# Two attention blocks: all probabilities normalised as they are split, with the low halves moved from GpSimd to VectorE

## What was changed

- Layer 0 now does what layer 1 did. After each exponential VectorE takes the reciprocal of the row sum and scales it by PSC; ScalarE's high half is written with that scale, and VectorE writes the low half as one multiply and subtract.
- ScalarE runs each exponential ahead of the high half of the unit before it, in both layers.
- The spread inverses on TensorE are gone, as are the copy of them and the staging of the product. VectorE splits the attention straight from PSUM into high and low halves with the constant factor 1/PSC, and the projection waits on VectorE's evacuation.
- GpSimd makes the high and the low half of the norm chunks. It no longer splits probabilities or attention.

```diff
@@ TensorE: pv0_piece
-                    pe.wait_ge(inv0_done, INV0_NO[(b, 2 * q + 1)] + 1)
                     bank_free(piece)
                     out = bank(piece)
-                    for i, tile in enumerate(order):
-                        for head in range(2):
-                            rows = slice(head * CH, head * CH + CH)
-                            spread_inverse(out[rows, (2 + i) * P:(3 + i) * P], row_cols(0, 2 * q + tile).start + head, CH)
@@ TensorE: proj_piece
-                        pe.wait_ge(att_lo, PV0_NO[("pv0", b, PAIRS * QUARTERS - QUARTERS + 2 * half + 1)] + 1)
+                        pe.wait_ge(evacuated, EVAC_NO[("pv0", b, PAIRS * QUARTERS - QUARTERS + 2 * half + 1)] + 1)
@@ ScalarE
-                def split_hi(k, layer, u):
-                    act.wait_ge(exp_done, k + 1)
+                def split_hi(k):
+                    act.wait_ge(inv_done, 2 * k + 2)
                     if k >= BOTH_SLOTS:
                         act.wait_ge(turned[k % BOTH_SLOTS], k // BOTH_SLOTS * DMA_INC)
...
+                    nc.scalar.activation(probs_hi[k % BOTH_SLOTS], probs32[k % P32_SLOTS], ACT.Copy,
+                                         scale=row_inv[:, row_col(k)]).then_inc(hi_done, 1)
...
                 for b, s in ALL_SLOTS:
+                    if (b, s) in UNIT_NO:
+                        exponentials(UNIT_NO[(b, s)], unit_at(b, s)[0])
                     back = earlier(b, s, 1)
-                    if back in UNIT_NO and unit_at(*back)[0] == 0:
-                        split_hi(UNIT_NO[back], *unit_at(*back))
-                    if (b, s) in UNIT_NO:
-                        exponentials(UNIT_NO[(b, s)], *unit_at(b, s))
-                    if back in UNIT_NO and unit_at(*back)[0] == 1:
-                        split_hi(UNIT_NO[back], *unit_at(*back))
+                    if back in UNIT_NO:
+                        split_hi(UNIT_NO[back])
@@ VectorE
+                def invert_sum(k):
+                    dve.wait_ge(exp_done, k + 1)
+                    col = row_col(k)
+                    v.reciprocal(row_inv[:, col], row_sum[:, col]).then_inc(inv_done, 1)
+                    dve.wait_ge(inv_done, 2 * k + 1)
+                    v.tensor_scalar(row_inv[:, col], row_inv[:, col], PSC, None, ALU.mult).then_inc(inv_done, 1)
+
+                def split_lo(k):
                     dve.wait_ge(hi_done, k + 1)
+                    v.scalar_tensor_tensor(probs_lo[k % BOTH_SLOTS], probs32[k % P32_SLOTS], row_inv[:, row_col(k)],
+                                           probs_hi[k % BOTH_SLOTS], ALU.mult, ALU.subtract).then_inc(lo_done, 1)
...
                 def att_of_pv0(piece):
...
-                    v.tensor_copy(nrm, out[:, 2 * P:4 * P]).then_inc(nrm_copied, 1)
-                    dve.wait_ge(nrm_copied, n + 1)
-                    for cols, home in att_homes(piece, 0):
-                        v.tensor_tensor(home, out[:, cols], nrm[:, cols], ALU.mult)
-                    if n >= 2:
-                        dve.wait_ge(att_lo, n - 1)
-                    v.tensor_tensor(pvs0[:, n % 2, :], out[:, 0:2 * P], nrm, ALU.mult).then_inc(evacuated, 1)
+                    for cols, hi in att_homes(piece, 0):
+                        last = v.tensor_scalar(hi, out[:, cols], 1.0 / PSC, None, ALU.mult)
+                    last.then_inc(att_hi, 1)
+                    dve.wait_ge(att_hi, PV0_NO[piece] + 1)
+                    for (cols, hi), (_, lo) in zip(att_homes(piece, 0), att_homes(piece, 1)):
+                        last = v.scalar_tensor_tensor(lo, out[:, cols], 1.0 / PSC, hi, ALU.mult, ALU.subtract)
+                    last.then_inc(evacuated, 1)
...
                     if (b, s) in UNIT_NO:
                         row_max(UNIT_NO[(b, s)])
                         row_bias(UNIT_NO[(b, s)], unit_at(b, s)[0])
+                    if earlier(b, s, 1) in UNIT_NO:
+                        invert_sum(UNIT_NO[earlier(b, s, 1)])
+                    if earlier(b, s, 2) in UNIT_NO:
+                        split_lo(UNIT_NO[earlier(b, s, 2)])
                     for piece in PIECES_AT.get(earlier(b, s, 1), ()):
                         if piece in RESID_NO:
                             residual0(piece)
-                    if has_l1(b):
-                        z_his(1, b - 1, Z1_AT.get(s - 1, ()))
-                    if has_next(b):
-                        z_his(0, b + 1, Z0_AT.get(s - 1, ()))
@@ GpSimd
-                def split_lo(k):
-                    pool.wait_ge(hi_done, k + 1)
-                    g.tensor_tensor(probs_lo[k % BOTH_SLOTS], probs32[k % P32_SLOTS], probs_hi[k % BOTH_SLOTS],
-                                    ALU.subtract).then_inc(lo0_done, 1)
...
+                        pool.wait_ge(z32_done, n + 1)
+                        g.tensor_copy(hi, zst[:, n % 2, :]).then_inc(z_hi, 1)
                         pool.wait_ge(z_hi, n + 1)
+                        g.tensor_tensor(lo, zst[:, n % 2, :], hi, ALU.subtract).then_inc(z_lo, 1)
```

More of the change, by code:

```diff
@@ L205, in unit_no @@
     return UNIT_NO[UNIT_SLOT[(layer, b, u)]]
[L210 to L218, removed]
 def tile_slots(d):
@@ L250 @@
 BOTH_SLOTS = 4
+ROW_COLS = 4
 RING0, RING1 = 3, 2
@@ L280, in build @@
         zstbuf = sb("z_staging", 2 * HALF)
-        pvsbuf = sb("pv_staging", 4 * P)
-        nrmbuf = sb("norm_staging", 2 * P)
         cst = sb("ident_gavg", 2 * P)
@@ L305, in build @@
         zst = zstbuf[:, :].rearrange("p (k t) -> p k t", k=2)
-        pvs0 = pvsbuf[:, :].rearrange("p (k t) -> p k t", k=2)
-        nrm = nrmbuf[:, :]
         w_qk = f16(wcurbuf[:, 0:1024]).rearrange("p (s c n o) -> p s c n o", s=2, c=CT, n=2)
@@ L350, in build @@
         exp_bias = small[:, 148:151]
-        row_sum = small[:, 152:164]
-        row_inv = small[:, 164:176]
+        row_sum = small[:, 152:152 + ROW_COLS]
+        row_inv = small[:, 164:164 + ROW_COLS]
         gn_stats = sb("gn_stats", CT * 12)
@@ L589, in build @@
         scores_done, neg_max_done, bias_done = sem("scores_done"), sem("neg_max_done"), sem("bias_done")
-        exp_done, inv0_done, inv1_done = sem("exp_done"), sem("inv0_done"), sem("inv1_done")
-        hi_done, lo0_done, lo1_done = sem("hi_done"), sem("lo0_done"), sem("lo1_done")
+        exp_done, inv_done = sem("exp_done"), sem("inv_done")
+        hi_done, lo_done = sem("hi_done"), sem("lo_done")
         turned = [sem(f"turned_{i}") for i in range(BOTH_SLOTS)]
@@ L596, in build @@
         proj_scaled, resid_done = sem("proj_scaled"), sem("resid_done")
-        nrm_copied, att_lo = sem("nrm_copied"), sem("att_lo")
-        y_scaled = sem("y_scaled")
+        att_hi, y_scaled = sem("att_hi"), sem("y_scaled")
         gn_in, gn_chain = sem("gn_in"), sem("gn_chain")
@@ L602, in build @@
         z32_done, z_hi, z_lo = sem("z32_done"), sem("z_hi"), sem("z_lo")
[L604 to L609, removed]
         def bank(piece):
@@ L615, in cols_of, with row_col @@
             return slice(half * HALF, half * HALF + HALF)
[L617 to L621, removed]
+        def row_col(k):
+            return slice(k % ROW_COLS, k % ROW_COLS + 1)
         def split_home(piece, s):
@@ L665, in turn @@
                             before = (1, b - 1, u - RING1 + TT)
-                    wait_lo(sp, k)
+                    sp.wait_ge(lo_done, k + 1)
                     if before in UNIT_SLOT:
@@ L819, in wait_turned @@
                     pe.wait_ge(turned[k % BOTH_SLOTS], (k // BOTH_SLOTS + 1) * DMA_INC)
-                def spread_inverse(out, col, rows):
-                    return nc.tensor.matmul(out, row_inv[:, col:col + 1].broadcast_to([P, rows]), ident,
-                                            start=True, stop=True)
                 def pv0_piece(piece):
@@ L940, in _, with exponentials @@
             def _(act):
-                def exponentials(k, layer, u):
-                    col = row_cols(0, u // 2).start + u % 2 if layer == 0 else row_cols(1, u).start
+                def exponentials(k, layer):
                     act.wait_ge(bias_done, k + 1)
                     if k >= P32_SLOTS:
-                        wait_lo(act, k - P32_SLOTS)
+                        act.wait_ge(lo_done, k - P32_SLOTS + 1)
                     nc.scalar.activation(probs32[k % P32_SLOTS],
@@ L949, in exponentials @@
                                          scale=exp_scale[:, layer:layer + 1],
-                                         accum_out=row_sum[:, col:col + 1]).then_inc(exp_done, 1)
-                def split_hi(k, layer, u):
-                    act.wait_ge(exp_done, k + 1)
+                                         accum_out=row_sum[:, row_col(k)]).then_inc(exp_done, 1)
+                def split_hi(k):
+                    act.wait_ge(inv_done, 2 * k + 2)
                     if k >= BOTH_SLOTS:
                         act.wait_ge(turned[k % BOTH_SLOTS], k // BOTH_SLOTS * DMA_INC)
[L956 to L961, removed]
```

(37 more changed lines are left out.)

## What the kernel has to compute

```python
# layer 0, eight heads
w = jnp.einsum('bct,bcs->bts', q * scale, k * scale)
w = jax.nn.softmax(w.astype(jnp.float32), axis=-1).astype(qkv.dtype)
a = jnp.einsum('bts,bcs->bct', w, v)
h = a.reshape(B, C, H, W)
h = jnp.einsum('oc,bchw->bohw', proj_w, h) + proj_b[None, :, None, None]
return x + h
...
# layer 1, one head, on the result of layer 0
scores = jnp.einsum('bci,bcj->bij', q, k) * scale
attn = jax.nn.softmax(scores, axis=-1)
out = jnp.einsum('bcj,bij->bci', v, attn).reshape(b, c, h, w)
out = conv1x1(out, proj_w, proj_b)
return x + out
```

## Where the time went without the edit

| engine | busy us | share of the span |
|---|---|---|
| PE (TensorE) | 2637.0 | 92% |
| PEld (weight loads) | 1640.1 | 57% |
| DVE (VectorE) | 1495.0 | 52% |
| ACT (ScalarE) | 1817.6 | 63% |
| POOL (GpSimd) | 1724.6 | 60% |

### One profiled run, no edit

How to read it: one execution, slowest core, us unless ns; L and a number is a source line. 1 busy time by engine, 2 the same in 40 slices (tenths; PEclk the granted TensorE clock), 3 DMA queues, 4 the chain that set the end, 5 groups by cost and what they waited for, 6 DMA issues and landing times.

```text
span 2878.9 us, 60943 instructions
## 1 busy us (share of the span) xinstructions
PE 2637.0 (92%) x25216; PEld 1640.1 (57%) x25216; DVE 1495.0 (52%) x2848; ACT 1817.6 (63%) x2576; POOL 1724.6 (60%) x1236
## 2 busy tenths in 40 slices
PE   8487699989999999998999899999999989999888
PEld 6354455566646665565546665466555656467546
DVE  4244554465645565455644556455654556445524
ACT  1286777666776567755686557756676657766341
POOL 0276778655685558646695557755686466855330
PEclk8598899999999999999999999999999999999999
DMA  6189896778867897877877788687978789768703
GB/s 196 55 156 167 162 196 143 149 142 171 175 140 145 149 182 141 162 148 155 180 140 139 156 163 169 139 160 135 191 137 157 140 173 176 143 127 140 171 15 74
DMA packets 1328517, 429.12 MB, mean 149 GB/s; under 512 B 1252336, under 2 KB 1301616, under 8 KB 1324784
## 3 DMA queue, kind: packets, MB, share of 16 engines
q1 hardware_dynamic: 1328240, 425.22, 74.7%
HBM read 100.06 MB, written 23.07 MB: 43 GB/s over the span
## 4 chain that ended last, share of the span: by engine, by line
PE 71%; POOL 9%; DMA 5%; DVE 5%; ACT 4%; issue 3%; SPq 0%; ACTq 0%
PE work L771 40%; PE work L847 12%; PE scores L800 9%; PE scores L771 8%; DMA probs_t<-probs_hl 5%; POOL probs_hl L1205 4%; PE work L822 2%; POOL nat L1210 2%; ACT probs L946 2%; DVE small L1033 1%; DVE work L1082 1%; POOL x_z L1241 1%; ACT probs_hl L960 1%; ACT staging L977 1%; DVE x_z L1086 1%
## 5 line engine op out<-in xcount | busy, mean ns | idle before, releaser
L1205 POOL TENSOR_TENSOR probs_hl<-probs,probs_hl 128x1024 f16<-128x1024 f32 x512 | 1096.1, 2148 | 51.9 <-ACT probs_hl L960 51.1
L1033 DVE TENSOR_REDUCE small<-scores 128x1 f32<-128x1024 f32 x576 | 700.5, 1216 | 687.3 <-PE scores L800 402.6
L946 ACT ACTIVATE probs<-scores,small 128x1024 f32<-128x1024 f32 x576 | 688.7, 1196 | 559.4 <-DVE small L1038 544.6
L960 ACT ACTIVATE probs_hl<-probs 128x1024 f16<-128x1024 f32 x512 | 535.5, 1046 | 17.8 <-DMA probs_t<-probs_hl 13.8
L1216 POOL TENSOR_TENSOR att_u<-pv_staging,att_u 128x256 f16<-128x256 f32 (+1 forms) x171 | 92.0, 549 | 576.5 <-DVE pv_staging L1074 571.4
L847 PE MATMUL work<-probs_t,nat 128*64 128x256 f16 x6144 | 380.4, 283 | 58.9 <-DMA probs_t<-probs_hl 58.9
L800 PE MATMUL scores<-nat 64*128 64x512 f16 x3072 | 386.8, 386 | 47.4 <-ACT probs L946 47.1
L771 PE MATMUL work<-z,wqkv_pair 128*128 128x512 f16 x1536 | 373.2, 398 | 59.3 <-POOL z L1241 28.5
L847 PEld LDWEIGHTS work<-probs_t,nat 128*64 128x64 f16 x6144 | 356.1, 115 | 65.3 <-DMA probs_t<-probs_hl 44.9
L771 PE MATMUL work<-probs_t,att_u 128*128 128x128 f16 x6144 | 354.3, 219 | 2.4 <-DMA probs_t<-probs_hl 2.4
L771 PEld LDWEIGHTS work<-probs_t,att_u 128*128 128x128 f16 x6144 | 344.1, 98 | 15.5 <-issue 11.5
(11 more groups left out here) (118 smaller groups left out, 2492.8 us busy)
## 6 DMA issues: line engine op xcount, KB each, us to landing
wide<-w_wide SPq DMA_DIRECT2D x23, 1024.0 KB, 6.3
wide<-x SPq DMA_DIRECT2D x21, 1024.0 KB, 6.1
wqkv_pair<-w_pairs SPq DMA_DIRECT2D x32, 512.0 KB, 4.6
y<-x_z SPq DMA_DIRECT2D x32, 512.0 KB, 4.9
probs_t<-probs_hl SPq DMA_TRANSPOSE x576, 4.5
wqkv_pair<-w_pairs SPq DMA_DIRECT2D x32, 256.0 KB, 3.8
z_staging<-x SPq DMA_DIRECT2D x32, 256.0 KB, 3.7
att_u<-x SPq DMA_DIRECT2D x16, 512.0 KB, 5.1
```

Of the source, the lines that this page charges most:

```text
L946: nc.scalar.activation(probs32[k % P32_SLOTS], scores[:, k % BANKS0, :, :].rearrange("p a t -> p (a t)"), ACT.Exp, bias=exp_bias[:, k % BA ...
L960: nc.scalar.activation(probs_hi[k % BOTH_SLOTS], probs32[k % P32_SLOTS], ACT.Copy, scale=scale)\
L1033: v.tensor_reduce(neg_max[:, k % BANKS0:k % BANKS0 + 1], scores[:, k % BANKS0, :, :], AX.XY, ALU.max, negate=True).then_inc(neg_max_done, 1)
L1205: g.tensor_tensor(probs_lo[k % BOTH_SLOTS], probs32[k % P32_SLOTS], probs_hi[k % BOTH_SLOTS], ALU.subtract).then_inc(lo0_done, 1)
```

## Timing with the edit

Run time went up by 2.0%.

The changed kernel takes 2945.81 us (2942.58 to 2954.79) against 2889.16 us before. The ratio is 1.0203, with a 95% interval of 1.0174 to 1.0231: it is slower by 57 us. The forecast was 2850 us, faster.

What follows compares the result with a forecast made beforehand. TensorE, busy for 92% of the span, was taken to bound the kernel. 2889 - 63 (spread inverses) - 15 (GpSimd's relief) + 40 (VectorE's queue) = 2851 us; predicted 2850 us, between 2790 and 2920 us.

Steps and rivals of the forecast that it cites:

- TensorE's saving: On TensorE ahead of the 128 layer-0 second products: dropping four spread inverses gives back 0.49 us each, 63 us in all.
- GpSimd's relief: GpSimd falls to about 700 us, splits queue less, and TensorE's 59 us of waits for transposed probabilities shrink by 15 us.
- VectorE's queue: Row maximum queues behind a low half on VectorE, delaying exponentials and score banks: 5 us in each of 8 periods, 40 us.
- VectorE goes to 2130 us: VectorE's busy time rises from 1495 to about 2130 us, 75% of the span and some 80% in the middle.
- It shows as longer waits for exponentials: The 40 us allowed for VectorE's queue appear as growth of TensorE's 47 us of waits for exponentials.
- The way to the other side: In-order VectorE falls behind in most of each period, waits grow 15 us a period: about 2930 us; slower had chance 0.22.

## Review

### Why the prediction was wrong

**The main cause.** The change moves layer 0's work on probabilities into VectorE's one in-order queue, and that queue, not TensorE, then sets the pace in part of every period. From slot 62 to slot 12 of the next period, where residuals are added too (the dense stretch), VectorE's busy share rose from 63% to 78%, its share of the chain that ended last from 9% to 44%, and the stretch grew from 94.0 to 105.5 us; the other slots shrank from 239.5 to 234.9 us. Moving the low halves alone made it 99.5 us, and taking the spread inverses off TensorE as well left it at 99.7 us: TensorE's work hardly counts there any more. Moving the low halves back to GpSimd in the changed kernel (with the multiplication left out) took the whole kernel from 2946 to 2900 us.

**A chain of runs that accounts for the 57 us.** Each is given as its difference to the kernel before in its own session, and each step is the difference of neighbours.

| kernel | to before | step |
|---|---|---|
| spreads gone | -46 | -46 |
| and low halves on VectorE | +26 | +72 |
| and norm high halves off VectorE, attention split straight from PSUM, no inverses at all in layer 0 | -2 | -28 |
| and inverses and scalings on VectorE | +42.5 | +45 |
| and the exponential ahead of a scaled high half: the changed kernel | +57 | +14 |

A step's size depends on what stands before it. The low halves' move alone, with the spreads still there, costs 26 us, not 72. The third step holds three things and the last one three as well (the order, the scaling, the wait for the inverse), and they were not taken apart. Against this chain the forecast missed by 95 us: 17 on TensorE's saving (46 instead of 63), 15 on GpSimd's relief, 49 on VectorE's queue (89 instead of 40) and 14 on ScalarE's new order, which had no term. The queue is the largest.

**TensorE gives back 0.49 us per second product, 63 us in all, on the path.** This step failed. The work went, but not all of the time: alone the removal gave 46 us, and waits for transposed probabilities grew by 23 us. With the low halves already on VectorE it gave 1 to 7 us (2916 to 2909 us, but 26.3 and 25.6 us above the kernel before of each session), and nothing in the dense stretch. Per period the removal alone had shortened the dense stretch by 1.7 us and the rest by 3.8; with the low halves on VectorE it lengthened the one by 0.2 and shortened the other by 1.1. TensorE then waits longer for the same probabilities: 97.7 us for transposes where it had been 63.3. A lower granted clock (0.957 against 0.962) can have hidden up to 14 us of this saving over the whole span (an estimate: span times one minus the clock, 125 and 111 us). A saving on the busiest engine and a load on the next one were added as if independent.

**VectorE goes to 2130 us; a low half costs 1.34 us, an inverse 0.31.** The durations were right: 1.35 and 0.31 us were measured. The total came to 2065.8 us. The changes of the groups (low halves +690, inverses +118, norm casts -119, evacuation of the product -51) add up to 2133 us. The page is below that, since it counts once where operations overlap, as the row maximum's scaling of 0.21 us and the reciprocal that starts 0.13 us after it do: the durations in the trace add up to 175 us more than the busy time in the changed kernel, and to 105 us more in the kernel before.

**The queue costs 5 us in each of 8 periods, 40 us.** The right engine and the right slots, but mis-sized by more than half. Low halves (+72) and inverses (+45), less what left VectorE (-28), come to 89 us. Two things were missed. The allowance rested mainly on an excess of VectorE's work over TensorE's, 41 us against 34 in slots 0 to 9, and no row showed the 34. In the traces these ten slots took 43.6 us before, with TensorE busy for 43.4 us, and 47.0 us after, with VectorE busy for 38.8 us (means of six periods). VectorE has no excess of work there; an operation at the head of its queue delays what stands behind it. Putting the residual ahead of the low half and the inverse, with the same work, gave back 15 us. And the inverses cost much for their size: 122 us of them cost 45 us, where the 690 us of low halves cost 72. That each inverse also waits for its exponential, ahead of the low half and the residual, is a likely reason that was not tested alone; these waits came to 33.7 us in the kernel from which the inverses were then taken.

**It shows as longer waits for exponentials.** This failed. Those waits went from 47.1 to 44.3 us. The waits for transposed probabilities grew by 41 us (58.9 to 99.8), those for the residual on VectorE from none in the list to 37.7 us and those for ScalarE's staging from 11.3 to 37.9 us. The row maximum kept its place near the head of VectorE's queue; what stands behind it came late. Counted from the end of the unit's exponential, layer 0's low half was done after 7.4 us before and after 9.7 us in the changed kernel (means over six periods).

**GpSimd's relief saves 15 us of waits for transposes.** This failed outright, in the sign: those waits grew by 41 us. They do not follow the low halves' place. With the low halves alone moved they were 63.3 us, with the spreads alone gone 81.6, with both 97.7, and in the changed kernel with the low halves back on GpSimd 97.8. They grew most where TensorE had lost the spreads. Nor did VectorE deliver the low half earlier than GpSimd: moved alone, it was done 8.9 us after its exponential instead of 7.4. GpSimd's own work fell to 793 us, not to about 700.

**ScalarE's new order was not priced.** In the kernel before, the high half of a unit filled the time in which ScalarE waited for the next row maximum. Behind the next exponential it cannot: over layer 0's units of six periods it started 1.2 us after the end of its own exponential in the second unit of a pair before and 5.6 us after, and in the first unit 2.2 and 4.0 us (worked out from the starts and durations in the two traces). It is the order that does this and not the wait for the inverse: with the order alone changed, the delays were 5.6 and 4.1 us. The order alone, in an otherwise untouched kernel, cost 23 us (2887 to 2909 us). It is the second cause. As the last step of the change it was worth 14 us together with the scaling of the high half, which takes 1137 ns instead of 1046.

**Not a cause.** GpSimd making the norm halves: putting the high ones back on VectorE gave 2940 us, not to be told from 2946. Nor is TensorE's clock the main part: the granted clock was 0.956 before and 0.952 after, and span times one minus the clock, 127 and 142 us, makes that at most 15 of the 74 us between the profiled executions, an estimate.

**The way to the other side** that the forecast gave, VectorE falling behind in most of each period and 2930 us, is near what came. Its time was 16 us too low, and VectorE sets the pace not in most of the period but mainly in under a third of it. How much of the 45 us of the inverses is their busy time and how much their wait for the exponential was not separated.

### What to carry to other kernels

Price a move onto the second engine by its share in the densest stretch of a period, not by its mean: at 78% of a stretch an in-order engine with waits in it already sets the pace. Do not add a saving on the bottleneck to a load on its neighbour before asking who bounds the stretch afterwards; here 46 us shrank to 7 or less, and to nothing in the dense stretch. And an operation can cost by its place in a queue alone: an exponential ahead of a high half was worth 23 us.

### What the runs showed of the hardware

GpSimd's stage splits, untouched by the change, became slower though GpSimd had less than half its work. The group of the 192 `nat` splits before and after:

```profile
L1210 POOL TENSOR_TENSOR nat<-staging,nat 128x512 f16<-128x512 f32 x192 | 224.9, 1172 | 212.3 <-ACT nat L980 211.6
```

```profile
L1135 POOL TENSOR_TENSOR nat<-staging,nat 128x512 f16<-128x512 f32 x192 | 289.8, 1511 | 1300.0 <-ACT nat L939 1300.0
```

The median stayed at 1.16 us, the longest went from 1.35 to 2.22 us: single operations are held. In the changed kernel 93 of the 192 took over 1.25 us. Each of these had begun while a VectorE low half ran, and was longer than the median by the time that was left of that low half, less about 0.14 us. With the low halves alone moved the mean was 1394 ns. The other way round, VectorE's norm casts took 1029 and 838 ns beside a loaded GpSimd and 685 and 487 ns with the low halves moved away from it. The Trainium skill, page "SBUF — State Buffer", section "Who interferes with whom", says that a VectorE operation with two SBUF inputs contends with a GpSimd operation that reads SBUF, and that the port pair they share is an exclusive lock. The trace agrees for the low halves, which read two SBUF operands: the mean of 1172 ns became 1511, and no operation was held that had begun before the low half.
